# State-space scans: decays in SBUF, one scan of 904 columns for two blocks, a PSUM bank for each other block's states

## What was changed

All four blocks' decays of a state index are kept in one SBUF tile (`decays_in`), where two PSUM banks took them in turn. The scans go in the order of blocks 0, 1, 2, 3; blocks 0 and 1 are scanned by one operation of 904 columns, and the scans of blocks 2 and 3 write to a PSUM bank each, in place of a shared one. The waits follow from this. To make room, `yz` shares its tile with `conv`, with two more waits for it. The core of the diff:

```diff
-    ORDER = (0, 2, 1, 3)
+    ORDER = (0, 1, 2, 3)
...
-        Y_BANK, A_BANK, HS_BANK, XZ = ps[0:4], ps[4:6], ps[6], ps[7]
+        Y_BANK, HS_BANK, XZ = ps[0:4], ps[4:6], ps[7]
...
-        yz = st.sbuf("yz", [P, IB, GT])
+        yz = conv
+        decays_in = st.sbuf("dA", [P, IB, GT])
...
-                        if i >= 2:
-                            act.wait_ge(s["scan_done"], SLOTS * hf.r + i - 1)
+                        if n:
+                            act.wait_ge(s["scan_done"], SLOTS * hf.r + i - IB + 1)
                         else:
-                            act.wait_ge(s["starts_zero"], 2 * hf.r + i + 1)
+                            act.wait_ge(s["starts_zero"], IB * hf.r + j + 1)
...
-                        nc.scalar.activation(rows(dA(i % 2))[:, :, lo:lo + N - 1],
+                        nc.scalar.activation(rows(decays_in[:, j, :])[:, :, lo:lo + N - 1],
...
+                            if hf.out_cols is not None:
+                                act.wait_ge(s["o_mm"], DK * (hf.outs + 1))
...
+                        if j == 1:
+                            return
                         dve.wait_ge(s["dbu_done"], 2 * q + j // 2 + 1)
-                        dve.wait_ge(s["dA_done"], IB * q + i % IB + 1)
-                        if j >= 2:
-                            state = HS_BANK[:, 0:GT]
-                            if 2 * q + j - 2 > 0:
-                                dve.wait_ge(s["hc_dve"], 2 * q + j - 2)
-                        else:
-                            state = hs[:, q % 2, j, :]
+                        if j == 0:
+                            dve.wait_ge(s["dA_done"], IB * q + 2)
                             if q >= 2:
                                 dve.wait_ge(s["hc_pool"], q - 1)
-                        nc.vector.tensor_tensor_scan(flow(state, hf.d), flow(dA(i % 2), hf.d), flow(dBu[:, q % 2, j, :], hf.d),
-                                                     0.0, ALU.mult, ALU.add).then_inc(s["scan_done"], 1)
+                            pair = lambda x: x.rearrange("p j t -> p (j t)")
+                            nc.vector.tensor_tensor_scan(flow(pair(hs[:, q % 2, :, :]), hf.d), flow(pair(decays_in[:, 0:2, :]), hf.d),
+                                                         flow(pair(dBu[:, q % 2, 0:2, :]), hf.d), 0.0, ALU.mult, ALU.add)\
+                                .then_inc(s["scan_done"], 2)
+                            return
+                        dve.wait_ge(s["dA_done"], IB * q + j + 1)
+                        if q:
+                            dve.wait_ge(s["hc_dve"], 2 * (q - 1) + j - 1)
+                        nc.vector.tensor_tensor_scan(flow(HS_BANK[j - 2][:, 0:GT], hf.d), flow(decays_in[:, j, :], hf.d),
+                                                     flow(dBu[:, q % 2, j, :], hf.d), 0.0, ALU.mult, ALU.add).then_inc(s["scan_done"], 1)
...
-                        nc.vector.tensor_tensor(hc[:, q % 2, j, :], HS_BANK[:, 0:GT], bc[:, q % RING, 1, :], ALU.mult)\
+                        nc.vector.tensor_tensor(hc[:, q % 2, j, :], HS_BANK[j - 2][:, 0:GT], bc[:, q % RING, 1, :], ALU.mult)\
...
+                            dve.wait_ge(s["xc_done"], IB * hf.fronts)
                             nc.vector.tensor_tensor(yz[:, j, :], Y_BANK[j][:, 0:GT], z[f][:, j, :], ALU.mult).then_inc(s["yz_done"], 1)
...
-                                if i % IB == AT[2] + 1:
+                                if i % IB == AT[3]:
                                     output_term(hf, i // IB, 2)
```

More of the change, by code:

```diff
@@ L1608, in rows, with starts @@
             return ap.rearrange("p (b n) -> p b n", n=N)
-        def dA(k):
-            return A_BANK[k][:, 0:GT]
-        def starts(k, d):
+        def starts(j, d):
             first = 0 if d == 0 else N - 1
-            return rows(dA(k))[:, :, first:first + 1]
+            return rows(decays_in[:, j, :])[:, :, first:first + 1]
         def fetch_weights(sp):
@@ L2024, in beside @@
                                                            in1=step[f][:, m, :], op0=ALU.max, op1=ALU.add).then_inc(s["step_done"], 1)
-                    for k in range(2):
-                        nc.vector.memset(starts(k, 0), 0.0).then_inc(s["starts_zero"], 1)
+                    for j in range(IB):
+                        nc.vector.memset(starts(j, 0), 0.0).then_inc(s["starts_zero"], 1)
                     for row in range(GB):
@@ L2041, in _ @@
                                 if i >= SLOTS - 2:
-                                    dve.wait_ge(s["scan_done"], SLOTS * hf.r + i + 1)
-                                    nc.vector.memset(starts(i % 2, 1 - hf.d), 0.0).then_inc(s["starts_zero"], 1)
+                                    for j in (0, 1) if i == SLOTS - 2 else (2, 3):
+                                        dve.wait_ge(s["scan_done"], SLOTS * hf.r + SLOTS - IB + (2 if j < 2 else j + 1))
+                                        nc.vector.memset(starts(j, 1 - hf.d), 0.0).then_inc(s["starts_zero"], 1)
                             if hf.lead and i in ROW_AT:
```

## The computation

```python
def _mamba(x, ...):                       # x: [B, L, D_MODEL]
    ...
    delta = jax.nn.softplus(dt @ dt_w.T + dt_b)
    A = -jnp.exp(A_log)
    deltaA = jnp.exp(jnp.einsum('bld,dn->bldn', delta, A))
    deltaBu = jnp.einsum('bld,bln->bldn', delta * xc, Bm)

    def step(h, inp):
        dA, dBu, c = inp
        h = dA * h + dBu
        y = jnp.einsum('bdn,bn->bd', h, c)
        return (h, y)
    _, ys = jax.lax.scan(step, h0, ...)
    y = ys.transpose(1, 0, 2) + xc * D_param
    y = y * jax.nn.silu(z)
    return y @ out_w.T

y_fwd + flip(_mamba(flip(x, 1), ...), 1)
```

## Where the time went without the edit

| what | value |
|---|---|
| time, median of 3 runs | 5107.26 us (5107.24 to 5112.17) |
| the profiled execution's own time | 5104.72 us |
| its span in the trace | 5103.0 us |
| TensorE busy | 4434.3 us, 87% |
| VectorE busy | 3497.5 us, 69% |
| GpSimd busy | 2461.5 us, 48% |
| ScalarE busy | 2189.1 us, 43% |

### Profiler output for the unedited kernel

The page is one execution under the profiler, slowest core; times in us unless marked ns, Lnnn a source line. Parts: engine busy times, 40 slices in busy tenths (PEclk is TensorE's granted clock), DMA queues, the critical chain, the costliest instruction groups (busy, mean ns, idle before and its releaser), DMA issues. The chain is left out here.

```text
span 5103.0 us, 64683 instructions
## 1 busy us (share of the span) xinstructions
PE 4434.3 (87%) x22312; PEld 2836.9 (56%) x22312; DVE 3497.5 (69%) x7136; ACT 2189.1 (43%) x4108; POOL 2461.5 (48%) x1575
## 2 busy tenths in 40 slices
PE   7888599858878888887887699997898999999999
PEld 4555267633333333333333355796444899999998
DVE  4764222249889899889898574312895788888885
ACT  3655011125555555555555454333664233333332
POOL 3442500069999999999999431000122132322332
PEclk8998799969999899999999899998999899999999
DMA  2003213322222222222222100374000100000000
GB/s 74 1 1 104 72 54 117 109 85 70 70 70 70 66 73 70 67 70 70 68 69 72 36 1 7 137 268 150 1 1 29 61 5 3 5 5 5 5 5 5
DMA packets 153109, 287.18 MB, mean 56 GB/s; under 512 B 24441, under 2 KB 135024, under 8 KB 144206
## 3 DMA queue, kind: packets, MB, share of 16 engines
q1 hardware_dynamic: 144926, 263.59, 15.5%
q0 software_dynamic: 6656, 14.04, 0.9%
q10 hardware_dynamic: 1200, 5.42, 0.3%
HBM read 252.33 MB, written 33.42 MB: 56 GB/s over the span
## 5 line engine op out<-in xcount | busy, mean ns | idle before, releaser
L1726 PE MATMUL ssm_ps<-ssm_hc,net_ident 128*128 128x452 f32 x2048 | 952.1, 591 | 184.4 <-DVE ssm_hc L1982 103.8
L1908 POOL TENSOR_TENSOR ssm_dBu<-ssm_du,ssm_bc 128x904 f32<-128x904 f32 x512 | 1066.1, 2105 | 3.2 <-POOL ssm_du L1926 1.8
L1827 ACT ACTIVATE ssm_ps<-ssm_step,ssm_decay 128x448 f32<-128x448 f32 x1024 | 648.2, 636 | 652.3 <-DVE ssm_ps L1972 437.3
L1726 PEld LDWEIGHTS ssm_ps<-ssm_hc,net_ident 128*128 128x128 f32 x2048 | 388.8, 202 | 718.2 <-issue 343.9
L1972 DVE TENSOR_TENSOR_SCAN ssm_ps<-ssm_ps,ssm_dBu 128x452 f32<-128x452 f32 x512 | 565.2, 1104 | 129.9 <-POOL ssm_dBu L1908 44.5
L1972 DVE TENSOR_TENSOR_SCAN ssm_hs<-ssm_ps,ssm_dBu 128x452 f32<-128x452 f32 x512 | 551.5, 1077 | 42.1 <-ACT ssm_ps L1827 37.9
L1919 POOL TENSOR_TENSOR ssm_hc<-ssm_hs,ssm_bc 128x904 f32<-128x904 f32 x256 | 538.9, 2105 | 72.1 <-DVE ssm_hs L1972 72.0
L3162 POOL TENSOR_TENSOR peer_hid<-peer_hid,peer_weight 128x452 f32<-128x452 f32 x256 | 288.6, 1165 | 525.4 <-ACT peer_weight L3112 525.4
L3027 PE MATMUL peer_ps<-peer_xn,peer_down 128*128 128x226 f32 x2048 | 439.3, 361 | 0.0
L3093 PE MATMUL peer_ps<-peer_hid,peer_up 128*128 128x226 f32 x2048 | 398.8, 355 | 2.7 <-POOL peer_hid L3162 2.2
L3093 PEld LDWEIGHTS peer_ps<-peer_hid,peer_up 128*128 128x128 f32 x2048 | 388.1, 190 | 11.2 <-POOL peer_hid L3162 4.1
(11 more groups left out here) (425 smaller groups left out, 7923.8 us busy)
## 6 DMA issues: line engine op xcount, KB each, us to landing
ssm_bc<-ssm_rows SPq DMA_DIRECT2D x256, 452.0 KB, 3.5
l_ff_w<-in_l_ffn_w SPq DMA_DIRECT2D x64, 1024.0 KB, 6.6
moe_w_gu<-in_moe_gate_up SPq DMA_DIRECT2D x16, 704.0 KB
slots_in<-rt_zeros SPq DMA_DIRECT2D x17, 640.0 KB, 8.6
moe_rows_in<-slots_in SPq DMA_DIRECT2D x16, 512.0 KB
slots_out<-xp_rows_out SPq DMA_DIRECT2D x16, 512.0 KB
moe_w_dn<-in_moe_down SPq DMA_DIRECT2D x16, 384.0 KB
peer_down<-in_peer_down_t SPq DMA_DIRECT2D x1, 4096.0 KB, 16.3
```

The costliest lines, as they stand in the source:

```text
L1726: nc.tensor.matmul(Y_BANK[j][:, 0:GT], c["ident"][:, :], hc[:, q % 2, j, :], start=False, stop=(n == S - 1))\
L1827: nc.scalar.activation(rows(dA(i % 2))[:, :, lo:lo + N - 1], rows(step[hf.d][:, j, :])[:, :, lo:lo + N - 1], ACT.Exp, scale=decay[hf.d][:, ...
L1908: nc.gpsimd.tensor_tensor(dBu[:, q % 2, j:j + 2, :], du[hf.d][:, j:j + 2, :], bc[:, q % RING, 0:1, :].to_broadcast([P, 2, GT]), ALU.mult). ...
```

## Measured

New time over old: 1.1698, so slower.

The changed kernel takes 5978.11 us (median of 8 runs, 5964.27 to 5982.08) where the kernel before takes 5107.18 us: 1.1698 times as long, 95% interval 1.1685 to 1.1711, or 871 us more. The profiled execution took 5990.95 us, with a span of 5988.9 us.

What follows compares the result with a forecast made beforehand. It took the scan stage to be bound by GpSimd, VectorE close behind; 3.6 to 3.8 us more an index times 256 indices, about 920 to 970 us, plus a little for imperfect alternation, gave 6075 us, range 5960 to 6210.

Steps and rivals of the forecast that it cites:

- Scans and products take turns.: Scan stage: VectorE scans with two SBUF operands and GpSimd's products exclude each other, so their times add up.
- The index costs 6.42 us of products plus 3.9 to 4.1 us of scans: Scan stage: products and scans sum to 10.3 to 10.5 us an index, 3.6 to 3.8 more than before.
- reserve for imperfect alternation: Scan stage: a little, of unstated size, added to the 920 to 970 us of growth for imperfect alternation.
- On VectorE alone the change is a gain: VectorE's scans: 4.1 us an index in place of 4.36, with two scans of 1077 ns becoming one of about 2.0 us.
- without turns the kernel would end near 5020 us: Scan stage: if scans do not take turns with GpSimd, an index falls to GpSimd's 6.42 us; kernel near 5020 us.
- the forecast 87: Scan stage: 87 us less if scans do not take turns with GpSimd and an index takes 6.42 us.
- VectorE's other work fits beside the products.: Scan stage: VectorE's work other than scans runs beside GpSimd's products, so nothing is added for it.

## Looking back

### Why the prediction was right in direction and mechanism, and where it was off

The main cause: moving the decays from PSUM to SBUF gives every scan on VectorE two SBUF operands, and such a scan and a GpSimd product exclude each other. Both engines had been nearly full (GpSimd 95%, VectorE 90% of the stretch), so work that had run side by side was put end to end. With the decays moved and nothing else altered, the kernel before took 6040 us, 1.18 times its time. With every scan of the changed kernel reading a constant in PSUM in place of its decays (which were still computed, stored in SBUF and waited for), order and waits untouched, it took 5186 us, 1.013 times the time before, against 1.170 for the change.

- **"Scans and products take turns."** Right. It was read from another layer of the same trace, where a VectorE operation of two SBUF operands took 1.38 us beside GpSimd and 0.62 alone. In the changed kernel the products grew from 2105 to a mean of 2824 ns and the short scans from about 1090 to 2472 ns, while the least of each stayed at 2079 and 1087 ns. The Trainium skill ("SBUF — State Buffer", section "SBUF: two separate sides") calls the pair of ports that the two engines share an exclusive lock, held for the whole instruction. The trace agrees that one engine stands while the other runs, but not for all of the recorded duration: a scan of 1.09 us added 0.8 us to a product of 2.09 us.
- **"The index costs 6.42 us of products plus 3.9 to 4.1 us of scans", 6075 us in all.** Right in form, too large in size. An index (one state index, all four blocks) took 10.15 us, so beside GpSimd's 6.42 us stood 3.73, not 3.9 to 4.1. The stage grew by 871 us instead of 920 to 970 and a little more, and the kernel took 5978 us, below the 6027 us (5107 and 920) at which the sum itself begins; it is the margin of the stated range, 5960 to 6210, that took it in. The mis-sized term is what a scan takes from the period, which was put at nearly its whole duration. The scans' own prices, 2.0 us for the long one and 1.1 for each short one, even make about 4.2 us, more than the term says. With a PSUM operand for the short scans alone, an index took 8.20 us (a single run): a short scan had cost 0.97 us for its 1.09, and 1.78 remained beside the products for the long one of 2.02. The 3.73 us were not all held products either: GpSimd was held for 2.37 us an index and idle for 1.36 (0.34 before), mostly waiting for scans, many of them held themselves. The reserve for imperfect alternation was not needed.
- **"On VectorE alone the change is a gain", and without turns the kernel would end near 5020 us.** The scans did become cheaper, 4.17 us an index without turns where they were 4.36. The 5020 us was wrong, and it did not show because the turns outweighed it. Without turns the changed kernel took 5186 us, more than the kernel before. The step took GpSimd's idle time, 0.34 us an index, to vanish; instead it grew, over all the scans, from 101 to 173 us. One scan for two blocks needs both blocks' decays, and on ScalarE two SiLU activations with their two table loads, 4.4 us, stood between them once in each half. With these moved one slot later, still without turns, the kernel took 5093 us, 0.4% under the kernel before. That is 21 us gained, a quarter of the forecast 87; GpSimd still idled for 78 us, and no other placement was tried.
- **"VectorE's other work fits beside the products."** Right: the output multiplications, with one PSUM operand, kept their 0.60 us, and VectorE was busy or held for 966 of 1000 us. The 10.15 us of an index are less than its products and scans make together (6.42 and 4.2), so the other work has left no mark on it.

### What to carry to other kernels

Where VectorE and GpSimd are both busy, look at where each VectorE operand lies before counting instructions. Here one operand in PSUM let scans and products run side by side, and both in SBUF put nearly all of the scans' time (3.73 of 4.2 us an index) on top of the products', whatever the change saved in operations. An operation that takes the place of two starts when the later of their inputs is there, so other work that stands between those inputs on the engine that makes them has to be moved behind both.

### What the runs showed of the hardware

A hold is shorter than the instruction that holds: a scan of 1.09 us stretched a product of 2.09 us to 2.88, by 0.8 us. By an estimate from the timeline, end and start overlap: the product that ended at 2413.08 us in GpSimd's timeline began its own 2.09 us at 2410.99, while the scan before it is recorded until 2411.21.

The place of the scan's first operand costs nothing by itself: not held, a scan of 452 columns took 1.09 us from SBUF and 1.09 us from PSUM, one of 904 columns 2.02 and 2.03 us (from PSUM it read a constant, the long scan a single column of it over and over).

And the profile shows neither the hold nor its owner as a wait: a held instruction counts as busy, so that VectorE looked busier (966 of 1000 us, before 898) while it did less (98.6 state indices in that time, before 148). The gap between the least and the median duration of one line, 1087 and 2458 ns for the short scans, is the sign.
